# Row maxima turned on VectorE in 32x32 blocks and placed by four transfers, in a fused attention and feed-forward kernel

**Trace summary.** The page is one execution under the profiler, slowest core; times in us unless marked ns, Lnnn a source line. Parts: engine busy times, 40 slices in busy tenths (PEclk is TensorE's granted clock), DMA queues, the critical chain, the costliest instruction groups (busy, mean ns, idle before and its releaser), DMA issues.

```text
span 485.1 us, 10402 instructions
## 1 busy us (share of the span) xinstructions
PE 446.5 (92%) x3221; PEld 304.9 (63%) x3221; DVE 391.7 (81%) x1333; ACT 324.3 (67%) x621; POOL 350.6 (72%) x440
## 2 busy tenths in 40 slices
...
GB/s 294 144 262 237 239 131 133 152 233 88 265 143 248 149 178 134 218 261 136 213 137 239 159 200 108 261 206 87 237 132 240 156 178 180 167 139 69 46 111 47
DMA packets 51697, 84.39 MB, mean 174 GB/s; under 512 B 9400, under 2 KB 14136, under 8 KB 51640
## 3 DMA queue, kind: packets, MB, share of 16 engines
...
## 4 chain that ended last, share of the span: by engine, by line
PE 60%; DMA 12%; POOL 10%; DVE 7%; ACT 4%; SPq 3%; issue 3%; POOLq 0%; ACTq 0%; DVEq 0%
PE ps_w L572 33%; PE ps_w L582 14%; PE ps_w L669 10%; DMA xn<-x 4%; DMA q_st<-minus_max 3%; ACT probs L803 3%; DVE ps_w L898 2%; POOL xn L399 2%; POOL probs L998 2%; PE ps_w L593 2%; POOL rot L446 1%; POOL rope_t L443 1%; DVE stats L869 1%; POOL high_low L458 1%; DMA k_st<-parts_k 1%
## 5 line engine op out<-in xcount | busy, mean ns | idle before, releaser
L898 DVE CUSTOM_DVE_ANT_0 ps_w<-ps_w,cst 128x384 f32<-128x384 f32 (+3 forms) x512 | 235.3, 521 | 37.3 <-PE ps_w L582 36.8
L803 ACT ACTIVATE probs<-ps_w 128x512 f32<-128x512 f32 x320 | 172.9, 623 | 24.9 <-PE ps_w L582 17.1
L998 POOL TENSOR_SCALAR_AFFINE_SELECT probs<-probs 128x256 f32<-128x256 f32 (+1 forms) x224 | 93.3, 441 | 67.3 <-ACT probs L803 66.9
L572 PE MATMUL ps_w<-xt_hi,wgu_hi 128*128 128x512 f32 x192 | 80.9, 421 | 0.1
L669 PE MATMUL ps_w<-probs,vals 128*32 128x512 f32 (+3 forms) x1024 | 79.9, 438 | 0.9 <-POOL probs L998 0.8
L572 PE MATMUL ps_w<-xt_lo,wgu_hi 128*128 128x512 f32 x192 | 76.5, 398 | 0.0
L582 PE MATMUL ps_w<-k_st,q_st 48*128 48x384 f32 (+3 forms) x512 | 67.9, 349 | 7.6 <-DMA k_st<-parts_k 4.8
L898 DVE DVE_READ_ACCUMULATOR2_ANT row_max<- 128x1 f32 x512 | 72.1, 141 | 0.0
L582 PE MATMUL ps_w<-q_st,k_st 49*128 49x384 f32 (+3 forms) x512 | 66.4, 343 | 4.1 <-DMA q_st<-minus_max 3.7
L582 PEld LDWEIGHTS ps_w<-k_st,q_st 48*128 48x128 f32 x512 | 42.9, 190 | 32.1 <-issue 16.2
L582 PEld LDWEIGHTS ps_w<-q_st,k_st 49*128 49x128 f32 x512 | 40.9, 185 | 34.1 <-issue 16.5
...
## 6 DMA issues: line engine op xcount, KB each, us to landing
...
```

What stands on the lines that cost most here:

```text
L572: last = pe.matmul(dst, w, m, start=(i == 0), stop=(i == len(terms) - 1))
L803: nc.scalar.activation(probs[:, 2 * c + a, :], w_of(kind, b, i // 2, a)[:, :], ACT.Exp, scale=QSCALE).then_inc(exp_done, 1)
L898: last = nc.vector.tensor_tensor_reduce(out=ps[:, col:col + w], in0=ps[:, col:col + w], in1=cst[:, C_MASK + SEQ - w:C_MASK + SEQ], scale=1 ...
L998: nc.gpsimd.affine_select(out=v, in_=v, compare_op=ALU.is_ge, fill=0.0, base=0, pattern=[[0, n], [1, P]], channel_multiplier=-1).then_inc( ...
```

**Starting point.**

| | us |
|---|---|
| median of 3 runs | 486.48 (485.88 to 488.83) |
| the profiled execution, its own time | 486.94 |
| the profiled execution, its span | 485.1 |
| TensorE matmul busy | 446.5 (92%) |
| VectorE busy | 391.7 (81%) |
| GpSimd busy | 350.6 (72%) |
| ScalarE busy | 324.3 (67%) |

**Computes.**

```python
def reference(x, wq, bq, wk, bk, wv, bv, wo, bo, w_gate, w_up, w_down):   # x: (8, 512, 256)
    xn = layernorm(x)
    q, k, v = (xn @ w + b for w, b in ((wq, bq), (wk, bk), (wv, bv)))     # 16 heads of 16
    q, k = apply_rope(q), apply_rope(k)
    scores = einsum('bhqd,bhkd->bhqk', q, k) / sqrt(16) + causal_mask
    s = softmax(scores) @ v @ wo + bo
    h = silu(xn @ (w_gate / 127).T) * (xn @ (w_up / 127).T)               # hidden 768
    g = silu(h @ (w_down / 127).T)
    return x + s * g
```

**Modification.** Step MT moves to VectorE: one `transpose` turns the four 32x32 blocks of columns 0 to 31 of `row_max`, each within its own 32 partitions, into `max_rows`. Block n then holds the maxima of queries 32n to 32n+31 of each tile of 128, one head and tile on each of its first 16 partitions. Step MD issues four transfers instead of two, one for each block, each of 16 pieces of 128 bytes. The constant row of `k_st` holds -1.0 in place of 1.0, and the negation on ScalarE is gone, as is the PSUM bank that the transpose took. The tables of all engines are written anew: besides the moved step they place other work in a somewhat different order (at the start of TensorE's table, for instance, `BO0.0` now stands first). A step HOT that no table used is deleted.

```diff
+BLOCK = 32
...
-WORK = {"A": ("dve", 2), "B": ("act", 2), "MT": ("act", 1), "XT": ("act", 1), "QK": ("act", 1), "V": ("act", 1),
+WORK = {"A": ("dve", 2), "B": ("act", 2), "XT": ("act", 1), "QK": ("act", 1), "V": ("act", 1),
...
     "pe": """
-        XT0.0@0 XT1.0@1 QK0.0@2 QK1.0@3 QK2.0@4 V0.0@5 QK3.0@6 BO0.0@7 V1.0@0 MX0.0@1 XT0.1@2 XT1.1@3 QK0.1@5 QK1.1@4 QK2.1@0
+        BO0.0@0 XT0.0@1 XT1.0@2 QK0.0@3 QK1.0@4 QK2.0@5 V0.0@6 V1.0@7 QK3.0@1 XT0.1@2 XT1.1@3 MX0.0@4 QK0.1@5 QK1.1@1 FLAG0.0 G0.0@6
...
-        minus_max = sb("minus_max", [P, 2, P], F32R)
+        max_rows = sb("max_rows", [P, 2, BLOCK], F32)
...
                 elif kind == "MD":
                     need(sp, max_ready, GROUPS * b + i + 1)
-                    for a in range(2):
-                        sp.dma_start(q_st[64 * a + STACK:64 * a + STACK + 1, 2 * i:2 * i + 2, :].bitcast(F32),
-                                     minus_max[8 * a:8 * a + 8, i % 2, :].bitcast(F32))\
+                    rows = q_st[STACK::64, 2 * i:2 * i + 2, :].rearrange("a p (q n c) -> a (p q) n c", n=P // BLOCK, c=BLOCK)
+                    for n in range(P // BLOCK):
+                        sp.dma_start(rows[:, :, n, :].bitcast(F32), max_rows[n * BLOCK:n * BLOCK + 16, i % 2, :])\
                             .then_inc(max_placed[i % 2], 16)
...
-                elif kind == "MT":
-                    need(pe, a_taken, (b * GROUPS + i + 1) * 2 * CHUNKS)
-                    dst = take_bank(kind, b, i)
-                    done(pe.transpose(dst[:, 0:P], row_max[:, i % 2, :], ident), kind, b)
                 elif kind == "B":
                     g, c = divmod(i, CHUNKS)
                     if c == 0:
-                        need(pe, max_placed[g % 2], 32 * (2 * b + g // 2 + 1))
+                        need(pe, max_placed[g % 2], 64 * (2 * b + g // 2 + 1))
...
-                elif kind == "MT":
-                    wait_full(act, kind, b, i)
-                    need(act, max_placed[i % 2], 32 * (2 * b + i // 2))
-                    nc.scalar.activation(minus_max[:, i % 2, :], w_of(kind, b, i)[:, 0:P], ACT.Identity, scale=-1.0).then_inc(max_ready, 1)
...
+                elif kind == "MT":
+                    need(dve, a_taken, (b * GROUPS + i + 1) * 2 * CHUNKS)
+                    need(dve, max_placed[i % 2], 64 * (2 * b + i // 2))
+                    nc.vector.transpose(max_rows[:, i % 2, :], row_max[:, i % 2, 0:BLOCK]).then_inc(max_ready, 1)
...
-                    nc.gpsimd.memset(k_st[:].bitcast(F32), 1.0).then_inc(ones_set, 1)
+                    nc.gpsimd.memset(k_st[:].bitcast(F32), -1.0).then_inc(ones_set, 1)
```

More of the change, by code:

```diff
@@ L76 @@
[L76 to L83, removed]
+        XL0.0 WL0.0 ID0.0 WL1.0 BI0.0 CL0.0 FL0.0 CL1.0 FL1.0 FL2.0 XL0.1 WS0.0 WS1.0 WS2.0 XL0.2 WS3.0 RD0.0 RD1.0 RD2.0 RL0.0
@@ new lines @@
+        WS0.1 MD0.0 WS1.1 RD3.0 MD1.0 WS2.1 WS3.1 XL0.3 RD0.1 OW0.0 MD2.0 RD1.1 MD3.0 SR0.0 WS0.2 SR1.0 OW1.0 RW0.0 VR0.0 BR0.0
+        RD2.1 MD0.1 WS1.2 SR2.0 RD3.1 OW2.0 OW3.0 SR3.0 VR1.0 MD1.1 WS2.2 RW1.0 WS3.2 BR1.0 RD0.2 OW0.1 SR0.1 XL0.4 MD2.1 RD1.2
+        MD3.1 WS0.3 SR1.1 OW1.1 WS1.3 RD2.2 RW0.1 ST0.0 VR0.1 MD0.2 BR0.1 SR2.1 RL0.1 RD3.2 OW2.1 OW3.1 SR3.1 MD1.2 RW1.1 WS2.3
+        BR1.1 WS3.3 VR1.1 XL0.5 RD0.3 SR0.2 MD2.2 RD1.3 WS0.4 MD3.2 SR1.2 WS1.4 ST0.1 OW0.2 OW1.2 RW0.2 RD2.3 BR0.2 VR0.2 RL0.2
@@ new lines @@
+        MD0.3 SR2.2 RD3.3 OW2.2 OW3.2 SR3.2 MD1.3 WS2.4 VR1.2 RW1.2 WS3.4 BR1.2 XL0.6 RD0.4 SR0.3 MD2.3 RD1.4 MD3.3 WS0.5 SR1.3
+        WS1.5 ST0.2 RW0.3 OW0.3 OW1.3 RD2.4 VR0.3 MD0.4 BR0.3 RD3.4 SR2.3 OW2.3 OW3.3 SR3.3 RL0.3 VR1.3 MD1.4 WS2.5 RW1.3 BR1.3
+        WS3.5 XL0.7 RD0.5 SR0.4 MD2.4 RD1.5 OW0.4 MD3.4 OW1.4 WS0.6 SR1.4 WS1.6 VR0.4 RD2.5 MD0.5 ST0.3 RW0.4 BR0.4 RD3.5 RL0.4
+        OW2.4 SR2.4 OW3.4 SR3.4 MD1.5 RW1.4 WS2.6 WS3.6 VR1.4 BR1.4 RD0.6 OW0.5 MD2.5 RD1.6 SR0.5 WS0.7 WS1.7 SR1.5 MD3.5 ST0.4
@@ L84 @@
+        RW0.5 OW1.5 VR0.5 MD0.6 RL0.5 BR0.5 RD2.6 SR2.5 RD3.6 OW2.5 OW3.5 SR3.5 MD1.6 VR1.5 RW1.5 WS2.7 BR1.5 WS3.7 OW0.6 SR0.6
+        RD0.7 MD2.6 ST0.5 RD1.7 MD3.6 OW1.6 SR1.6 RD2.7 MD0.7 RW0.6 VR0.6 RD3.7 BR0.6 SR2.6 RL0.6 OW2.6 SR3.6 MD1.7 OW3.6 RW1.6
+        VR1.6 BR1.6 SR0.7 MD2.7 OW0.7 MD3.7 ST0.6 OW1.7 SR1.7 RW0.7 VR0.7 BR0.7 RL0.7 ST0.7
     """,
     "pe": """
-        XT0.0@0 XT1.0@1 QK0.0@2 QK1.0@3 QK2.0@4 V0.0@5 QK3.0@6 BO0.0@7 V1.0@0 MX0.0@1 XT0.1@2 XT1.1@3 QK0.1@5 QK1.1@4 QK2.1@0
@@ L87 @@
[L87 to L90, removed]
@@ new lines @@
+        QK2.1@7 U0.0@2 G1.0@3 G2.0@5 A0.0@41 A1.0@63 A2.0@05 A3.0@24 A4.0@16 A5.0@37 A6.0@05 U1.0@2 U2.0@4 QK3.1@1 A7.0@63 A8.0@70
+        G3.0@1 B0.0@56 G4.0@3 B1.0@25 B2.0@61 U3.0@7 A9.0@24 B3.0@50 A10.0@63 G5.0@1 U4.0@2 U5.0@5 V0.1@4 A11.0@70 B4.0@16 PV0.0@3
+        A12.0@21 B5.0@74 PV1.0 PV2.0 PV3.0 A13.0@60 A14.0@74 A15.0@23 XT0.2@1 XT1.2@6 DN0.0@5 A16.0@01 B6.0@67 QK0.2@4 B7.0@26
+        PV4.0@3 B8.0@70 QK1.2@2 B9.0@64 A17.0@75 G0.1@0 A18.0@16 A19.0@47 DN1.0@2 A0.1@51 B10.0@64 PV5.0 B11.0@07 B12.0@56 A1.1@42
@@ new lines @@
+        PV6.0 PV7.0 B13.0@10 A2.1@74 QK2.2@3 G1.1@2 B14.0@56 A3.1@74 B15.0@10 PV8.0@3 PV9.0 A4.1@57 B16.0@62 PV10.0 PV11.0 A5.1@14
+        B17.0@06 B18.0@52 V1.1@7 U0.1@0 A6.1@16 A7.1@54 B19.0@27 U1.1@3 G2.1@1 QK3.2@2 U2.1@6 PV12.0@7 A8.1@51 B0.1@02 B1.1@34
+        PV13.0 PV14.0 PV15.0 A9.1@50 B2.1@62 G3.1@3 U3.1@1 B3.1@74 A10.1@50 B4.1@63 G4.1@2 U4.1@5 U5.1@7 G5.1@4 V0.2@6 A11.1@01
+        B5.1@32 A12.1@45 PV0.1@6 PV1.1 PV2.1 PV3.1 A13.1@01 B6.1@32 A14.1@47 XT0.3@6 XT1.3@5 DN0.1@3 B7.1@20 A15.1@14 A16.1@67
@@ new lines @@
+        QK0.3@5 QK1.3@2 B8.1@10 B9.1@46 A17.1@57 OP0.0@2 A18.1@10 A19.1@54 OP1.0@3 G0.2@6 DN1.1@7 PV4.1@1 B10.1@05 B11.1@64 A0.2@23
+        PV5.1 PV6.1 PV7.1 B12.1@70 B13.1@52 A1.2@63 A2.2@41 G1.2@7 QK2.3@0 B14.1@65 B15.1@34 A3.2@21 PV8.1@0 PV9.1 A4.2@65 B16.1@23
+        B17.1@14 PV10.1 PV11.1 B18.1@72 A5.2@63 V1.2@0 B19.1@51 A6.2@64 A7.2@73 U0.2@2 G2.2@5 U1.2@6 QK3.3@1 B0.2@47 A8.2@32
+        PV12.1@5 PV13.1 PV14.1 PV15.1 B1.2@13 A9.2@04 B2.2@26 U2.2@7 A10.2@51 B3.2@03 B4.2@24 G3.2@6 G4.2@0 G5.2@5 U3.2@7 U4.2@3
@@ new lines @@
+        U5.2@6 V0.3@1 B5.2@24 A11.2@05 A12.2@71 PV0.2@3 PV1.2 PV2.2 PV3.2 A13.2@05 B6.2@27 A14.2@41 XT0.4@3 XT1.4@6 DN0.2@2 B7.2@07
+        A15.2@53 A16.2@64 QK0.4@1 QK1.4@0 OP0.1@2 B8.2@57 B9.2@31 A17.2@06 PV4.2@4 A18.2@52 A19.2@70 A0.3@31 DN1.2@6 OP1.1@5 A1.3@27
+        B10.2@03 B11.2@16 PV5.2 PV6.2 PV7.2 B12.2@50 B13.2@32 A2.3@17 G0.3@6 A3.3@45 B14.2@01 G1.3@7 QK2.4@3 PV8.2@4 A4.3@26
+        B15.2@50 B16.2@71 PV9.2 PV10.2 PV11.2 B17.2@35 B18.2@20 A5.3@67 U0.3@1 V1.3@3 A6.3@56 A7.3@24 B19.2@07 G2.3@1 U1.3@5 QK3.4@0
@@ new lines @@
+        U2.3@7 B0.3@62 A8.3@31 B1.3@50 PV12.2@4 PV13.2 PV14.2 PV15.2 A9.3@37 B2.3@62 A10.3@15 G3.3@0 G4.3@6 G5.3@3 B3.3@47 B4.3@12
+        A11.3@05 U3.3@6 U4.3@4 U5.3@0 V0.4@7 A12.3@15 B5.3@32 PV0.3@6 PV1.3 PV2.3 PV3.3 A13.3@40 B6.3@37 A14.3@12 XT0.5@6 XT1.5@5
+        DN0.3@3 B7.3@47 A15.3@06 A16.3@15 QK0.5@2 QK1.5@0 OP0.2@4 A17.3@67 B8.3@32 B9.3@10 OP1.2@5 A18.3@36 A19.3@27 A0.4@14 DN1.3@0
+        PV4.3@5 B10.3@36 B11.3@27 A1.4@14 PV5.3 PV6.3 PV7.3 B12.3@36 B13.3@12 A2.4@07 B14.3@54 G0.4@3 G1.4@6 QK2.5@0 A3.4@73 PV8.3@1
@@ new lines @@
+        A4.4@25 B15.3@47 B16.3@06 PV9.3 PV10.3 PV11.3 B17.3@34 B18.3@72 A5.4@06 V1.4@5 A6.4@13 A7.4@04 B19.3@76 U0.4@2 U1.4@1
+        QK3.5@7 G2.4@3 U2.4@6 A8.4@50 B0.4@42 PV12.3@1 PV13.3 PV14.3 PV15.3 B1.4@73 A9.4@54 A10.4@02 B2.4@61 G3.4@7 G4.4@3 U3.4@5
+        G5.4@6 B3.4@40 B4.4@17 U4.4@2 V0.5@3 U5.4@4 A11.4@05 A12.4@63 B5.4@21 PV0.4@7 PV1.4 PV2.4 PV3.4 B6.4@05 A13.4@26 A14.4@13
+        XT0.6@7 XT1.6@4 DN0.4@0 A15.4@52 A16.4@67 B7.4@41 QK0.6@3 QK1.6@5 G0.5@4 OP0.3@2 A17.4@16 B8.4@35 B9.4@07 OP1.3@4 A18.4@23
@@ new lines @@
+        A19.4@15 A0.5@06 DN1.4@7 PV4.4@4 B10.4@23 A1.5@15 B11.4@06 PV5.4 PV6.4 PV7.4 B12.4@21 B13.4@30 A2.5@76 G1.5@5 B14.4@42
+        A3.5@17 A4.5@30 QK2.6@6 PV8.4@4 PV9.4 B15.4@12 A5.5@73 B16.4@65 PV10.4 PV11.4 A6.5@01 B17.4@72 B18.4@63 V1.5@5 A7.5@07
+        B19.4@21 A8.5@64 U0.5@3 U1.5@5 QK3.6@0 G2.5@7 B0.5@23 B1.5@16 PV12.4@0 PV13.4 PV14.4 PV15.4 B2.5@57 A9.5@42 A10.5@31 U2.5@6
+        G3.5@5 G4.5@4 B3.5@72 B4.5@30 U3.5@1 U4.5@5 G5.5@7 V0.6@4 U5.5@2 A11.5@36 A12.5@01 B5.5@54 PV0.5@7 PV1.5 PV2.5 PV3.5
@@ new lines @@
+        A13.5@36 A14.5@50 B6.5@41 XT0.7@7 XT1.7@2 DN0.5@3 A15.5@64 A16.5@71 B7.5@25 QK0.7@0 QK1.7@3 G0.6@2 B8.5@65 B9.5@40 A17.5@71
+        OP0.4@3 A18.5@65 A19.5@74 A0.6@01 PV4.5@2 OP1.4@6 DN1.5@5 B10.5@74 B11.5@01 A1.6@36 PV5.5 PV6.5 PV7.5 B12.5@74 B13.5@30
+        A2.6@51 B14.5@62 QK2.7@7 G1.6@4 A3.6@53 PV8.5@0 B15.5@16 A4.6@27 B16.5@54 PV9.5 PV10.5 B17.5@13 A5.6@65 PV11.5 B18.5@24
+        B19.5@71 V1.6@6 A6.6@35 A7.6@24 A8.6@70 U0.6@1 G2.6@6 QK3.7@3 U1.6@5 B0.6@26 B1.6@34 PV12.5@1 PV13.5 PV14.5 PV15.5 A9.6@72
@@ new lines @@
+        B2.6@06 A10.6@53 G3.6@1 U2.6@4 U3.6@7 B3.6@02 B4.6@65 G4.6@1 U4.6@0 V0.7@3 G5.6@2 U5.6@4 B5.6@61 A11.6@57 PV0.6@3 PV1.6
```

(61 more changed lines are left out.)

145 lines of the change are left out of this document (31 added, 114 removed).

**After the run.** Slower: a run takes 1.3% more time than it did.

| | before | changed |
|---|---|---|
| median of 4 runs | 487.65 us (485.88 to 493.39) | 496.26 us (491.67 to 500.27) |
| ratio, 95% interval | | 1.0131 (1.0078 to 1.0183) |
| the profiled execution, time and span | 486.94 and 485.1 us | 491.67 and 489.9 us |

The change makes the kernel 1.3% slower. The ratio comes from the fast runs of each kernel alone and is smaller than the quotient of the two medians (1.018), so it makes the loss some 6 us where the medians make it 8.6. The profiled execution of the changed kernel is its fastest, so its trace shows less of the loss than the medians do.

The account below looks back on a forecast made before the run. The prediction took TensorE to bound the kernel where the change acts. From 486.5 us it took off 8 us for the transposes and added 2 us for the transfer queue, giving 480.5 us, with a range of 473 to 490 us.

Parts of the forecast that it names:

- the queue's price: Transfer queue: four issues for two start the last piece 1.3 us later; likely net loss 2 us, at most 22 us.
- a reserve: Transfer queue: its 51.3 us of waiting for the maxima, set against the cost of the added issues.
- The term for the transfers behind the maxima: Transfer queue: added issues delay stacked queries and keys; named only for the slower outcome, nothing in the sum.
- TensorE's 8 us: TensorE: removing 32 transposes, each counted as 0.26 us of the chain, shortens the span by about 8 us.
- The tables, which the prediction gave nothing: All engines' tables: they also move other work, which was given no effect on the time.
- The way to slower: Shared transfer queue: 64 further issues, 42 us, add 12 us of waits against 8 saved: 490.5 us, chance 0.15.

**Why the prediction was wrong.**

The prediction was 480.5 us, from 8 us gained on TensorE and 2 us lost on the transfer queue. Measured were 496.26 us beside 487.65 us, ratio 1.0131 (1.0078 to 1.0183).

- **The main cause: four transfers in place of two.** The 32x32 turn leaves the maxima in four blocks of partitions, and each block is its own issue on the one queue that carries every transfer of the kernel. With the kernel before and only its placing split into the same four transfers, the time was 497.01 us, 10 us more (ratio 1.0165, 1.0077 to 1.0254, which makes 4 to 12 us). With two of the four left out of the changed kernel from batch 1 on, it was 486.91 us, 9 us less than the changed kernel (some 8 us by the ratios 0.9959 and 1.0131). An issue is shorter (0.50 us against 0.65), but the 32 placings take 71.6 us of the queue instead of 44.4, by the timelines. The DMA engines themselves carry no more: their busy share is 59.3% against 59.2%.

  The Trainium skill ("VectorE: DVE Perf Modes", section "The three transpose paths") says that VectorE's transpose can't span its banks of 32 and gives independently turned 32x32 blocks. The case agrees: the changed kernel places each of its 32 turns by four transfers, 128 issues in all.

- **Where the loss is paid.** In the changed kernel it isn't paid in waits for the maxima: TensorE's weight loads wait 8.0 us for them, 11.7 us before. It is paid by what stands behind them in the queue. GpSimd's wait for the inverse row sums rose from 17.7 to 36.7 us, and their landing held the chain of waits for 21.8 us instead of 4.3; with two of the four transfers left out these were 23.4 and 4.0 us. In the kernel before with four transfers it is the other way round: there the weight loads wait 24.8 us for the maxima, and the landing of the maxima holds the chain for 27.7 us instead of 16.7.

- **The step that was mis-sized: the queue's price.** The prediction took 2 us as the net, since half of the issues find the maxima early and the maxima no longer wait for TensorE and ScalarE. The first half was a misreading. In the kernel before, the first issue starts within 0.15 us of the finished maxima in 21 of 32 groups, in the changed kernel in 26: in most groups the queue waits for the maxima, so each added issue delays the placing and all that follows. The row that says that was at hand, the queue's 51.3 us of waiting for the maxima, and it was booked as a reserve. The second half did come: from the last maximum to its finished turn it took 153.9 us over 32 groups before and 117.2 us after. The longer placings took 27 us of those 37 back, so that the last issue ended only 7.6 us earlier (199.1 us against 206.7 after the last maximum, over 32 groups). Two inputs of the sum were off as well. The wait for the placed maxima was taken as 11.7 + 3.7 us, 17 times; the 3.7 us lie within the 11.7, and there are 12 waits. And the added issues were priced at 1.3 us for each placing; they measured 0.85 us. The term for the transfers behind the maxima was left at nothing in the sum, and it is where the changed kernel loses.

- **The step that failed: TensorE's 8 us.** TensorE is busy for 98.6% of the middle stretch (295.8 of 300 us), and the prediction took removed work there as gained time, one for one, with 0.26 us for each transpose. That was one of the long pieces: in the trace of the kernel before, the next matmul starts 0.08 us (median) after a transpose starts, 3.7 us for all 32. And not even that was gained. With the 32 transposes left out of the kernel before it took 490.07 us, ratio 1.0025 (0.9976 to 1.0074), and TensorE was busy for 446.9 us where it had been for 446.5 us. With two of the four transfers left out of each placing from batch 1 on, so that the issues are as many as before but for batch 0, the changed kernel was only 0.4% faster than the kernel before (ratio 0.9959, 0.9924 to 0.9993): that is all that the turn on VectorE and the new tables are seen to gain when the issues don't cost. That the transposes stood where TensorE would else have waited fits these runs, but isn't shown wait by wait.

- **The tables, which the prediction gave nothing.** The changed step with the old tables took 503.98 us, so the new tables save some 8 us of a larger loss. With only the order of the transfers put back, the changed kernel took 537.80 us, and the old step with the new tables 533.41 us. One way through the runs goes +10 us for the four transfers, a further +7 us for the turn on VectorE without the transposes under the old tables (503.98 against 497.01), and -8 us for the new tables. These are differences of medians, each uncertain by some us, and they add up by the way that they are taken, so their sum proves nothing.

- **The way to slower was named in part.** It was a queue shared by all transfers that delays the maxima and what stands behind them, at 490.5 us with a chance of 0.15, and it still counted 8 us as saved on TensorE. The queue and what stands behind the maxima is what happened; the later maxima and the 8 us are not. The range ended 6 us too low.

What stays open: why the turn on VectorE with the old tables is 7 us slower than four transfers alone (their runs don't overlap: 502.02 us and above, 500.00 us and below). From the end of the turn, or of the negation, to the first issue it takes 62.2 us over 32 groups there, against 9.4 us: the maxima are ready earlier, but the old order of the queue isn't there yet. That explains why nothing is gained by the earlier turn, not why 7 us are lost. Also not tried was to issue the two further transfers from another engine. The Trainium skill ("DMA: Bandwidth & Descriptors", section "Rules for kernel authors") says that spreading transfers over issuing engines saves only the sequencer's issue time. That issue time is what this kernel lacks, by the 10 us that two further issues cost the kernel before and the 9 us that leaving two out gave the changed one; but no run here shows the gain.
